# Cross-attention and a gated feed-forward on one core: probabilities turned by DMA, the weights' low parts made once

## The chip, the cores and the metric

One core of a Trainium2 chip runs the whole kernel. The metric is the time of one execution on the device in microseconds; of several runs the median counts. A profiled execution shows when each instruction ran on TensorE (PE, its weight loads PEld), VectorE (DVE), ScalarE (ACT), GpSimd (POOL) and SyncE (SP), whose queue issues most transfers.

## The reference, cut to what matters

```python
x = x + attention(layernorm(x), ctx, ctx)         # 16 batches x 256 tokens x 512; 16 heads of 32; causal
gate = einsum('bsd,hd->bsh', layernorm(x), w_gate)  # 2048 hidden
up = einsum('bsd,hd->bsh', layernorm(x), w_up)
x = x + einsum('bsh,dh->bsd', silu(gate) * up, w_down)
```

In attention the keys and the values are both the context; the softmax runs over the 256 keys with the causal mask. All inputs are float32.

## The kernel before, in words

TensorE works with operands split in a high and a low part, and a product of two such operands is three matmuls: high x high, low x high, high x low. This is done for the scores, for gate and up (L635), for down (L618), and with bf16 and f16 parts for probabilities x values (L577).

**Passes.** The work is a pipeline over pairs of batches. In one pass the attention of a pair (32 heads) runs beside the feed-forward of the pair before. FIRST does 16 heads and no feed-forward, SECOND 32 heads beside the feed-forward of one batch, six MIDDLE passes 32 heads beside that of two batches, LAST_HEADS the last 16 heads beside two batches, LAST only the feed-forward of the last batch. A pass has 38 ticks of three parts; each engine's `run` walks through ticks and parts in the same order, so the order of the instructions on each engine is written out by hand. With four token tiles a tick has 15 products of the feed-forward (MM_TICK), in the order of `feed_forward_order`.

**Attention of head t.** Scores go to PSUM in part 0 of tick t (L553); VectorE masks them and finds the maximum (L734); ScalarE takes the exponentials in part 1 (L901). One tick later TensorE turns the 128x384 probabilities in three transposes into `pt_ps` (L563), ScalarE copies the scaled f16 high part (L931), VectorE makes the low part from PSUM (L753). Another tick later TensorE multiplies by the values (L577) and VectorE collects the head (L763); after every fourth head it divides by the sums and adds into `x_att` (L772, L780). The lags are LAG_T = 1 and LAG_V = 2.

**Stacks.** Every four ticks TensorE turns queries and keys of four heads (L526), ScalarE and VectorE split them (L914, L742), and `fill_stack` on SyncE copies 12 pieces within SBUF into `stacks` (L398), three for each head j of the four.

**Weights.** FIRST loads all weights and keeps rounded high parts in SBUF (`gu_hi`, `dn_hi`). The low parts don't fit: in every pass SyncE loads the full weights again, one of 16 gate/up tiles or 8 down groups of 512 KB at a time (`gu_raw`, `dn_raw`, L405, L408), and GpSimd subtracts the high part (`gu_lo` L1044, `dn_lo` L1050). In LAST VectorE does so for the gate and up tiles (L817). GpSimd also makes the low part of the hidden values (L1036), small powers for the norms (L1011, L1016) and parts of the values.

**Feed-forward.** After the 12 matmuls of gate tile j ScalarE takes tanh (L956) and VectorE the product (L787), which frees the one gate bank; after up VectorE multiplies (L795), ScalarE copies the high part (L960) and GpSimd makes the low part. The norms for the next pass stand at the end of a pass: VectorE writes `y_in` (L723) and TensorE turns it (L591). `x_in` is normed at L697. The end of a pass stores the result and SyncE waits for it (L469).

The few lines that the steps of the prediction touch:

```python
mm = pe.transpose(pt_ps[:, n * P:(n + 1) * P], probs[:, t % 2, n * P:(n + 1) * P], ident[:])   # L563
act.activation(pt_hi[:, t % 2, :], pt_ps[:, 0:3 * P], ACT.Copy, scale=P_SCALE)                 # L931
pool.tensor_tensor(gu_lo[:, j % 2].rearrange("p u k n -> p (u k n)"), raw,                     # L1044
sp.wait_ge(out_stored, 16 * (tokens(i - 1, step.fed[-1]) + 1))                                 # L468
```

## Time and profile before

| | |
|---|---|
| median of 3 runs | 1479.05 us (1478.34 to 1484.25) |
| the profiled execution, its own time | 1483.65 us |
| its span | 1481.5 us |
| busy: PE, DVE, POOL, ACT | 95%, 69%, 51%, 38% of the span |
| transfers | 216.06 MB, mean 146 GB/s |
| mean granted TensorE clock | 0.993 |

The span goes from the first to the last instruction; the execution's own time holds what lies around it. Busy time is the union of an engine's instructions. A matmul's record is longer than its turn on the engine, since matmuls are pipelined; the distance from one start to the next is what one costs. "Idle before" is the time in which the engine had nothing, with what ended it.

### The profile page before, as it was taken

The page shows a single profiled execution, that of the slowest core. Times are in us where ns is not written, and L with a number is a line of the kernel's source. Part 1 is how long each engine was busy: PE and PEld are TensorE (multiplying, and loading weights), DVE is VectorE, ACT ScalarE, POOL GpSimd, SP SyncE. Part 2 cuts the span into 40 slices and gives each one's busy share as a digit, 9 for nine tenths or more (in the row PEclk, how much of TensorE's full clock was granted, in tenths as well). Part 3 has the DMA queues.
Part 4 walks back from the last instruction along what each step waited for, and adds up shares of the span by engine and source line. Part 5 has one row for each costly group of instructions (what it writes and reads, how often), then busy time and mean ns, then how long its engine had stood idle before and what let it go on. Part 6 is the DMA issues. An engine that isn't in the chain of part 4 may idle for free.

```text
span 1481.5 us, 24585 instructions
## 1 busy us (share of the span) xinstructions
PE 1407.0 (95%) x8256; PEld 1144.8 (77%) x8256; DVE 1027.1 (69%) x2618; ACT 559.6 (38%) x1229; POOL 758.7 (51%) x453
## 2 busy tenths in 40 slices
PE   6798879999999999999999999999999999999998
PEld 5687767777777877787777787787777787778787
DVE  5779967777587766778667776777667776664466
ACT  5445424433344423443244433344244442431111
POOL 1156644554554554464555455445545555546555
PEclk9999989999999999999999999999999999999999
DMA  7675636353453435434363444635354353532363
GB/s 256 220 222 156 177 117 191 105 155 104 136 185 114 145 103 186 144 118 143 103 207 109 142 134 134 179 110 156 93 179 147 114 154 99 185 99 85 107 206 114
DMA packets 103306, 216.06 MB, mean 146 GB/s; under 512 B 16656, under 2 KB 47376, under 8 KB 102288
## 3 DMA queue, kind: packets, MB, share of 16 engines
q1 hardware_dynamic: 99728, 201.92, 44.4%
q10 hardware_dynamic: 3456, 12.58, 2.4%
q8 instruction: 68, 1.11, 0.3%
q14 instruction: 54, 0.44, 0.1%
HBM read 150.99 MB, written 8.39 MB: 108 GB/s over the span
## 4 chain that ended last, share of the span: by engine, by line
PE 66%; DVE 10%; issue 7%; DMA 6%; POOL 6%; SPq 5%; ACT 1%; DVEq 0%; POOLq 0%; ACTq 0%
PE down_ps L618 18%; PE up_ps L635 16%; PE gate_ps L635 16%; PE pt_ps L563 4%; DMA gu_raw<-gu_dram 4%; SPq L398 4%; PE pv_ps L577 3%; POOL gu_lo L1044 3%; PE score_ps L553 3%; DMA out_dram<-x_ffn 2%; DVE y_in L723 2%; PE turn_ps L526 2%; POOL dn_lo L1050 2%; DVE x_in L697 2%; PE score_ps L547 1%
## 5 line engine op out<-in xcount | busy, mean ns | idle before, releaser
L1044 POOL TENSOR_TENSOR gu_lo<-gu_raw,gu_hi 128x1024 fp32r<-128x1024 f32 x121 | 292.5, 2417 | 185.1 <-DMA gu_raw<-gu_dram 184.3
L1036 POOL TENSOR_TENSOR h_lo<-h_full,h_hi 128x512 fp32r<-128x512 f32 (+1 forms) x144 | 180.5, 1254 | 205.8 <-ACT h_hi L960 204.9
L931 ACT ACTIVATE pt_hi<-pt_ps 128x384 f16<-128x384 f32 x256 | 125.2, 489 | 316.7 <-PE pt_ps L563 315.1
L635 PE MATMUL gate_ps<-yt_hi,gu_hi 128*128 128x512 f32 (+1 forms) x576 | 218.3, 379 | 14.6 <-POOL gu_lo L1044 7.2
L1050 POOL TENSOR_TENSOR dn_lo<-dn_raw,dn_hi 128x1024 fp32r<-128x1024 f32 x72 | 173.3, 2407 | 106.5 <-PE down_ps L618 99.8
L734 DVE CUSTOM_DVE_ANT_0 probs<-score_ps,mask 128x128 f32<-128x128 f32 (+1 forms) x512 | 161.5, 352 | 90.0 <-PE score_ps L553 83.3
L635 PE MATMUL gate_ps<-yt_lo,gu_hi 128*128 128x512 f32 (+1 forms) x576 | 220.7, 383 | 0.0
L635 PE MATMUL gate_ps<-yt_hi,gu_lo 128*128 128x512 f32 (+1 forms) x576 | 220.2, 382 | 0.0
L635 PE MATMUL up_ps<-yt_lo,gu_hi 128*128 128x512 f32 (+1 forms) x576 | 220.1, 382 | 0.0
L635 PE MATMUL up_ps<-yt_hi,gu_lo 128*128 128x512 f32 (+1 forms) x576 | 219.8, 382 | 0.0
L635 PE MATMUL up_ps<-yt_hi,gu_hi 128*128 128x512 f32 (+1 forms) x576 | 215.8, 375 | 3.9 <-DVE h_full L795 3.9
L901 ACT ACTIVATE probs<-probs,neg_max 128x128 f32<-128x128 f32 (+1 forms) x512 | 204.5, 447 | 27.5 <-DVE neg_max L734 27.5
L960 ACT ACTIVATE h_hi<-h_full 128x512 fp32r<-128x512 f32 (+1 forms) x144 | 84.1, 584 | 331.2 <-DVE h_full L795 330.5
L618 PE MATMUL down_ps<-dn_hi,h_hi 128*128 128x512 f32 x498 | 200.6, 403 | 2.4 <-DVE x_ffn L808 1.6
L618 PE MATMUL down_ps<-dn_lo,h_hi 128*128 128x512 f32 x498 | 202.5, 407 | 0.0
L618 PE MATMUL down_ps<-dn_hi,h_lo 128*128 128x512 f32 x498 | 201.1, 404 | 0.0
L808 DVE TENSOR_TENSOR x_ffn<-x_ffn,down_ps 128x512 f32<-128x512 f32 x233 | 158.8, 682 | 59.7 <-PE down_ps L618 58.5
L753 DVE SCALAR_TENSOR_TENSOR pt_lo<-pt_ps,pt_hi 128x384 f16<-128x384 f32 x256 | 141.5, 553 | 56.2 <-ACT pt_hi L931 54.5
L787 DVE SCALAR_TENSOR_TENSOR h_full<-h_full,gate_ps 128x512 f32<-128x512 f32 (+1 forms) x144 | 90.1, 626 | 80.5 <-ACT h_full L956 80.5
L635 PEld LDWEIGHTS gate_ps<-yt_hi,gu_hi 128*128 128x128 f32 x576 | 109.8, 191 | 34.0 <-issue 11.3
L563 PE MATMUL pt_ps<-ident,probs 128*128 128x128 f32 x768 | 132.8, 284 | 2.5 <-ACT probs L901 1.9
L563 PEld LDWEIGHTS pt_ps<-ident,probs 128*128 128x128 f32 x768 | 100.7, 145 | 36.3 <-issue 5.1
(97 smaller groups left out, 2462.3 us busy)
## 6 DMA issues: line engine op xcount, KB each, us to landing
gu_raw<-gu_dram SPq DMA_DIRECT2D x128, 512.0 KB, 3.5
stacks<-split SPq DMA_DIRECT2D x720, 64.0 KB, 2.0
dn_raw<-dn_dram SPq DMA_DIRECT2D x72, 512.0 KB, 3.6
x_in<-x_dram SPq DMA_DIRECT2D x16, 512.0 KB, 5.2
ctx_in<-ctx_dram SPq DMA_DIRECT2D x16, 512.0 KB, 7.4
out_dram<-x_ffn SPq DMA_DIRECT2D x30, 256.0 KB, 4.4
x_att<-x_dram SPq DMA_DIRECT2D x7, 1024.0 KB, 6.0
x_ffn<-x_att SPq DMA_DIRECT2D x7, 1024.0 KB, 4.9
```

The lines of the kernel that those rows point to most:

```text
L563: mm = pe.transpose(pt_ps[:, n * P:(n + 1) * P], probs[:, t % 2, n * P:(n + 1) * P], ident[:])
L618: mm = pe.matmul(down_bank(a, b, step)[:], (h_lo if term == 1 else h_hi)[:, hh, b * P:(b + 1) * P], dn_lo[:, hh] if term == 2 else dn_hi[: ...
L635: mm = pe.matmul((gate_ps, up_ps)[u][:, columns(step)], gu_lo[:, a % 2, u, k] if term == 2 else gu_hi[:, a, u, k], (yt_lo if term == 1 els ...
L734: dve.tensor_tensor_reduce(probs[:, t % 2, lo:hi], score_ps[:, tile * 2 * P:tile * 2 * P + hi - lo], mask[:, m:], -SCALE, -NEG, ALU.add, A ...
L753: dve.scalar_tensor_tensor(out=pt_lo[:, t % 2, :], in0=pt_ps[:, 0:3 * P], scalar=P_SCALE, in1=pt_hi[:, t % 2, :], op0=ALU.mult, op1=ALU.su ...
L787: dve.scalar_tensor_tensor(out=hf, in0=hf, scalar=1.0, in1=gate_ps[:, columns(step)], op0=ALU.add, op1=ALU.mult).then_inc(gate_free, 1)
L808: dve.tensor_tensor(x, x, down_bank(k, tile, step)[:], ALU.add).then_inc(down_free, 1)
L901: act.activation(p, p, ACT.Exp, bias=neg_max[:, t % 2, tile:tile + 1], scale=-1.0).then_inc(exp_done, 1)
L931: act.activation(pt_hi[:, t % 2, :], pt_ps[:, 0:3 * P], ACT.Copy, scale=P_SCALE).then_inc(pt_hi_done, 1)
L1036: pool.tensor_tensor(h_lo[:, j % per, columns(step)], h_full[:, j % 2, columns(step)], h_hi[:, j % per, columns(step)].bitcast(F32), ALU.s ...
L1044: pool.tensor_tensor(gu_lo[:, j % 2].rearrange("p u k n -> p (u k n)"), raw, gu_hi[:, j].bitcast(F32).rearrange("p u k n -> p (u k n)"), A ...
L1050: pool.tensor_tensor(dn_lo[:], dn_raw[:], dn_hi[:, per * k:per * (k + 1)].bitcast(F32), ALU.subtract).then_inc(dn_lo_done, 1)
```

## The change

- The probabilities are no longer turned on TensorE. ScalarE's high part and VectorE's low part are now made from `probs` in SBUF, before the turn and in the tick of the scores (parts 1 and 2), side by side in `p_parts`. SyncE turns both with one transposing DMA per head, 128 x 768 f16 values, into `pt`; both have PT = 3 buffers. TensorE multiplies by the values three ticks after the scores, in part 1, when that DMA has landed.
- `fill_stack` is spread: in the tick after the turn of queries and keys SyncE issues the three transfers of head 0 and ScalarE those of head 2; a tick later SyncE those of head 1 and ScalarE those of head 3.
- In SECOND GpSimd makes the low parts as before, and SyncE stores each in DRAM; GpSimd waits for that store before it writes the buffer again. From the first MIDDLE pass on SyncE loads the low parts from there, three buffers for gate/up, two for down, each when TensorE has done with the buffer. GpSimd and VectorE make no low part of a weight after SECOND.
- The second pair of norms at the end of a pass is moved by one or two parts.

The diff, cut to its core:

```diff
-LAG_T, LAG_V = 1, 2
+LAG_V = 3
+PT = 3
...
-Y_STATS = {(18, 2): 0, (19, 2): 1, (33, 2): 2, (34, 0): 3}
-Y_MOMENTS = {(20, 0): 0, (34, 0): 1}
+Y_STATS = {(18, 2): 0, (19, 2): 1, (34, 1): 2, (34, 2): 3}
+Y_MOMENTS = {(20, 0): 0, (34, 2): 1}
 Y_RSTD = Y_MOMENTS
-Y_NORM = {(30, 1): 0, (32, 1): 1, (34, 2): 2, (35, 1): 3}
-Y_TURNED = {(31, 0): 0, (33, 0): 1, (35, 1): 2, (36, 0): 3}
+Y_NORM = {(30, 1): 0, (32, 1): 1, (35, 0): 2, (35, 2): 3}
+Y_TURNED = {(31, 0): 0, (33, 0): 1, (35, 2): 2, (36, 1): 3}
...
+GU_LO, DN_LO = 3, 2
...
-        gu_lo = sb("gu_lo", [P, 2, 2, kd, P], F32R)
-        dn_lo = sb("dn_lo", [P, per, dim], F32R)
+        gu_lo = sb("gu_lo", [P, GU_LO, 2, kd, P], F32R)
+        dn_lo = sb("dn_lo", [P, DN_LO, per, dim], F32R)
+        gu_lo_dram = nc.dram_tensor("gu_lo_dram", (h_tiles, P, 2 * kd * P), F32, kind="Internal").ap()
+        dn_lo_dram = nc.dram_tensor("dn_lo_dram", (groups, P, per, dim), F32, kind="Internal").ap()
...
+        p_parts = sb("p_parts", [P, PT, 2, 3 * P], F16)
+        pt = sb("pt", [P, PT, 6, P], F16)
...
+        def fill_from(engine, i, g, j):
+
+            for r, parts in enumerate((slice(0, 3, 2), slice(0, 4, 3), slice(1, 3, 1))):
+                engine.dma_start(stacks[HD * r:HD * r + HD, g % 2, j, :, :].bitcast(F32),
+                                 split[HD * j:HD * j + HD, parts, :].bitcast(F32)).then_inc(stack_loaded[g % 2][j], 16)
...
-                for j in range(4):
-                    for r, parts in enumerate((slice(0, 3, 2), slice(0, 4, 3), slice(1, 3, 1))):
-                        sp.dma_start(stacks[HD * r:HD * r + HD, g % 2, j, :, :].bitcast(F32),
-                                     split[HD * j:HD * j + HD, parts, :].bitcast(F32)).then_inc(stack_loaded[g % 2][j], 16)
+                fill_from(sp, i, g, 0)
...
+            def keep_gu_lo(j):
+
+                sp.wait_ge(gu_lo_done, j + 1)
+                sp.dma_start(gu_lo_dram[j], flat(gu_lo[:, j % 2].bitcast(F32))).then_inc(gu_lo_stored[j % 2], 16)
...
+                elif n >= GU_LO:
+                    sp.wait_ge(up_done, h_tiles + n - GU_LO + 1)
+                b, _ = gu_lo_use(i, j)
+                sp.dma_start(flat(gu_lo[:, b].bitcast(F32)), gu_lo_dram[j]).then_inc(gu_lo_loaded[b], 16)
...
+            def turn_probs(i, t):
+                n = heads(i, t)
+                sp.wait_ge(p_lo_done, n + 1)
+                if n >= PT:
+                    sp.wait_ge(pv_done, n - PT + 1)
+                sp.dma_start_transpose(pt[:, n % PT], p_parts[:, n % PT].rearrange("p a n -> p (a n)")
+                                       ).then_inc(pt_loaded[n % PT], 16)
+
             def attention(i, t, step):
+                if t - 1 in step.heads:
+                    turn_probs(i, t - 1)
                 if t == 8 and step.batches >= 1:
                     load_batch(i, 1)
                 if t == 24 and step.batches == 2:
                     load_batch(i, 2)
-                if fill_at(t, step) is not None and not direct(i, fill_at(t, step)):
-                    fill_stack(i, fill_at(t, step))
+                if filled_at(i, t - 1, step) is not None:
+                    fill_stack(i, filled_at(i, t - 1, step))
+                if filled_at(i, t - 2, step) is not None:
+                    fill_from(sp, i, filled_at(i, t - 2, step), 1)
...
+                        if kind == "up" and step is SECOND:
+                            if a + 2 < h_tiles:
+
+                                keep_gu_lo(a + 2)
+                            if a + 4 < h_tiles:
+                                load_gu(a + 4)
+                            if a + 2 == h_tiles:
...
+                        if kind == "up" and step is not SECOND:
+                            load_gu_lo(h_tiles * (i - 2) + a + GU_LO)
...
+                        if kind == "down" and b == step.fed[-1] and step is not SECOND:
+                            load_dn_lo(groups * (i - 2) + a + DN_LO)
...
-            def turn_probs(i, t):
-
-                pe.wait_ge(exp_done, 2 * heads(i, t) + 2)
-                if not none(heads(i, t)):
-                    pe.wait_ge(pt_lo_done, heads(i, t))
-                for n in range(3):
-                    mm = pe.transpose(pt_ps[:, n * P:(n + 1) * P], probs[:, t % 2, n * P:(n + 1) * P], ident[:])
-                mm.then_inc(pt_done, 1)
...
-                pe.wait_ge(pt_lo_done, heads(i, t) + 1)
+                pe.wait_ge(pt_loaded[heads(i, t) % PT], turns(heads(i, t)))
...
-                                           part[:, t % 2, b * P:(b + 1) * P],
+                                           pt[:, heads(i, t) % PT, 3 * part + b],
...
+                        buffer, count = gu_lo_use(i, a)
+                        pe.wait_ge(gu_lo_loaded[buffer], count)
...
-                        if part == 1 and t - LAG_T in step.heads:
-                            turn_probs(i, t - LAG_T)
-                        if part == 2 and t - LAG_V in step.heads:
+                        if part == 1 and t - LAG_V in step.heads:
                             values(i, t - LAG_V)
...
-                    dve.wait_ge(pt_done, heads(i, t) - 1)
+                    dve.wait_ge(p_lo_done, heads(i, t) - 1)
...
-                dve.wait_ge(pt_hi_done, heads(i, t) + 1)
-                dve.scalar_tensor_tensor(out=pt_lo[:, t % 2, :], in0=pt_ps[:, 0:3 * P], scalar=P_SCALE,
-                                         in1=pt_hi[:, t % 2, :], op0=ALU.mult, op1=ALU.subtract
-                                         ).then_inc(pt_lo_done, 1)
+                dve.wait_ge(p_hi_done, heads(i, t) + 1)
+                dve.scalar_tensor_tensor(out=p_parts[:, heads(i, t) % PT, 1, :], in0=probs[:, t % 2], scalar=P_SCALE,
+                                         in1=p_parts[:, heads(i, t) % PT, 0, :], op0=ALU.mult, op1=ALU.subtract
+                                         ).then_inc(p_lo_done, 1)
...
-                        if part == (2 if step.fed else 1) and t - LAG_T in step.heads:
-                            split_probs_lo(i, t - LAG_T)
+                        if part == 2 and t in step.heads:
+                            split_probs_lo(i, t)
...
-                        if part == 2 and t - LAG_V in step.heads:
+                        if part == 1 and t - LAG_V in step.heads:
                             collect_head(i, t - LAG_V)
...
-                                if step is LAST and a + 2 < h_tiles:
-                                    weights_gu_lo(i, a + 2, step)
...
+            def fill_stack(i, g):
+
+                act.wait_ge(turn_lo_done, fill_use(i, g) + 1)
+                if not none(fills(i, g - 1)):
+
+                    act.wait_ge(scores_done, heads(i, 4 * (g - 1)))
+                fill_from(act, i, g, 2)
...
-                act.wait_ge(pt_done, heads(i, t) + 1)
-                if not none(heads(i, t) - 1):
-
-                    act.wait_ge(pv_done, heads(i, t) - 1)
-                act.activation(pt_hi[:, t % 2, :], pt_ps[:, 0:3 * P], ACT.Copy, scale=P_SCALE
-                               ).then_inc(pt_hi_done, 1)
+                n = heads(i, t)
+                act.wait_ge(exp_done, 2 * n + 2)
+                if n >= PT:
+
+                    act.wait_ge(pt_loaded[n % PT], turns(n - PT))
+                act.activation(p_parts[:, n % PT, 0, :], probs[:, t % 2], ACT.Copy, scale=P_SCALE
+                               ).then_inc(p_hi_done, 1)
 
...
-                        if part == 1 and t - LAG_T in step.heads:
-                            split_probs_hi(i, t - LAG_T)
                         if part == 1 and t in step.heads:
                             exponentials(i, t)
+                            split_probs_hi(i, t)
...
+                        if part == 2 and filled_at(i, t - 1, step) is not None:
+                            fill_stack(i, filled_at(i, t - 1, step))
+                        if part == 2 and filled_at(i, t - 2, step) is not None:
+                            fill_from(act, i, filled_at(i, t - 2, step), 3)
...
-                                if step is not LAST:
-
-                                    pool.wait_ge(up_done, h_tiles * (i - 1) + a + 1)
-                                    weights_gu_lo(i, a + 2, step)
-                            if kind == "down" and b == step.fed[-1] and (step is not LAST or a + 1 < groups):
+                                if step is SECOND and a + 2 < h_tiles:
+
+                                    pool.wait_ge(up_done, a + 1)
+                                    pool.wait_ge(gu_lo_stored[a % 2], 16 * (a // 2 + 1))
+                                    weights_gu_lo(a + 2)
+                            if kind == "down" and b == step.fed[-1] and step is SECOND and a + 1 < groups:
 
                                 pool.wait_ge(down_done, sums(i, a, b, step) + 1)
```

## Rows read from the trace of the kernel before

**Rows 1.** Page, part 1: busy us (share of span) xinstructions.

```profile
PE 1407.0 (95%) x8256; PEld 1144.8 (77%) x8256; DVE 1027.1 (69%) x2618; ACT 559.6 (38%) x1229; POOL 758.7 (51%) x453
```

**Rows 2.** Windows by pass: us, busy of each engine, clock, DMA share, GB/s.

```profile
0.00:78.40 78.40, 55.38 (x274) 45.91 (x274) 51.41 (x149) 39.29 (x75) 18.03 (x23) 1.00 0.69 238
78.40:212.20 133.80, 114.04 (x881) 102.84 (x881) 110.94 (x304) 59.97 (x148) 79.28 (x52) 0.94 0.54 162
212.20:1254.60 1042.40, 1017.95 (x5859) 811.74 (x5857) 738.08 (x1922) 405.44 (x888) 540.32 (x313) 1.00 0.46 139
1254.60:1405.90 151.30, 149.77 (x769) 120.21 (x768) 79.03 (x184) 42.07 (x87) 80.76 (x43) 1.00 0.38 120
1405.90:1481.50 75.60, 69.84 (x481) 64.13 (x480) 47.60 (x63) 12.84 (x32) 40.27 (x24) 1.00 0.47 160
```

**Rows 3.** Timeline of PE: start us, us, line, operation, idle before.

```profile
643.33 0.40 PE L635 MATMUL gate_ps<-yt_lo,gu_hi 128*128 128x512 f32 x1
643.56 0.49 PE L563 MATMUL pt_ps<-ident,probs 128*128 128x128 f32 x3
643.81 0.49 PE L635 MATMUL gate_ps<-yt_hi,gu_lo 128*128 128x512 f32 x1
644.13 0.39 PE L618 MATMUL down_ps<-dn_hi,h_hi 128*128 128x512 f32 x1
```

**Rows 4.** Chain of waits by line: 0 to 78.4, 78.4 to 212.2, 212.2 to 1254.6.

```profile
by line: PE score_ps L547 24.4%; issue 17.4%; PE pt_ps L563 11.0%; PE turn_ps L526 6.8%; DMA x_in<-x_dram 5.3%; PE pv_ps L577 5.1%; DVE y_in L723 4.9%; DVE x_in L697 2.7%; DVE in_stats L681 2.5%; DVE probs L734 1.9%; DVE stacks L742 1.8%; P
...
by line: issue 10.2%; PE gate_ps L635 9.1%; PE down_ps L618 7.9%; PE up_ps L635 7.7%; DVE heads_out L772 6.5%; SPq L398 5.9%; DVE y_in L723 4.8%; POOL gu_lo L1044 3.5%; PE pt_ps L563 3.5%; DVE probs L734 3.5%; DMA dn_raw<-dn_dram 2.8%; DVE 
...
by line: PE down_ps L618 19.0%; PE up_ps L635 17.3%; PE gate_ps L635 16.6%; issue 6.3%; DMA gu_raw<-gu_dram 5.0%; PE pt_ps L563 4.3%; SPq L398 4.3%; PE pv_ps L577 3.7%; POOL gu_lo L1044 3.7%; PE score_ps L553 3.1%; DMA out_dram<-x_ffn 2.3%;
```

**Rows 5.** Timeline, all engines, around a gap of PE at 372.5.

```profile
371.93 2.37 POOL L1050 TENSOR_TENSOR dn_lo<-dn_raw,dn_hi 128x1024 fp32r<-128x1024 f32 x1
372.00 2.57 DVE L723 TENSOR_SCALAR y_in<-x_att,y_moments,y_rstd 128x512 f32<-128x512 f32 x1 [0.21 <-POOL y_rstd L1016]
...
374.63 0.66 PE L591 MATMUL pt_ps<-ident,y_in 128*128 128x128 f32 x4 [1.75 <-DVE y_in L723]
...
375.70 0.53 DVE L723 TENSOR_SCALAR y_in<-x_att,y_moments,y_rstd 128x512 f32<-128x512 f32 x1
```

**Rows 6.** Groups by line, 212.2 to 1254.6: busy us, mean ns, idle before.

```profile
L1044 POOL TENSOR_TENSOR gu_lo<-gu_raw,gu_hi 128x1024 fp32r<-128x1024 f32 x96 | 232.3, 2419 | 170.0 <-DMA gu_raw<-gu_dram 169.3
...
L635 PE MATMUL gate_ps<-yt_hi,gu_hi 128*128 128x512 f32 x385 | 154.7, 402 | 7.0 <-POOL gu_lo L1044 5.4 <-DVE h_full L787 1.5
...
L1050 POOL TENSOR_TENSOR dn_lo<-dn_raw,dn_hi 128x1024 fp32r<-128x1024 f32 x49 | 117.8, 2404 | 38.6 <-PE down_ps L618 38.5
L753 DVE SCALAR_TENSOR_TENSOR pt_lo<-pt_ps,pt_hi 128x384 f16<-128x384 f32 x192 | 106.1, 552 | 39.9 <-ACT pt_hi L931 38.3
...
L787 DVE SCALAR_TENSOR_TENSOR h_full<-h_full,gate_ps 128x512 f32<-128x512 f32 x96 | 65.8, 686 | 48.6 <-ACT h_full L956 48.6
...
L956 ACT ACTIVATE h_full<-gate_ps 128x512 f32<-128x512 f32 x96 | 56.9, 593 | 68.9 <-PE gate_ps L635 68.9
...
L780 DVE TENSOR_TENSOR x_att<-x_att,heads_out 128x256 f32<-128x256 f32 x48 | 38.8, 808 | 2.1
...
L723 DVE TENSOR_SCALAR y_in<-x_att,y_moments,y_rstd 128x512 f32<-128x512 f32 x24 | 31.1, 1295 | 1.2 <-POOL y_rstd L1016 1.2
```

**Rows 7.** Timeline of SP's queue: one load; the 12 issues of one stack.

```profile
409.44 7.67 SPq L398 DMA_DIRECT2D stacks<-split  x12
...
632.62 0.33 SPq L405 DMA_DIRECT2D gu_raw<-gu_dram  x1
```

**Rows 8.** Page, part 6, DMA issues: KB each, median us to landing.

```profile
gu_raw<-gu_dram SPq DMA_DIRECT2D x128, 512.0 KB, 3.5
stacks<-split SPq DMA_DIRECT2D x720, 64.0 KB, 2.0
```

**Rows 9.** Waits of SP's queue: us in total, times, longest.

```profile
SPq L469 <- DMA out_dram<-x_ffn: 30.3, 8, 4.1
```

More of the change, by code:

```diff
@@ L245, in heads, with turns @@
             return H_PAIR * i + t - HEADS
+        def turns(n):
+            return 16 * (n // PT + 1)
         def fills(i, g):
@@ L342, in pieces_at, with raw_gu, gu_lo_use, dn_lo_use @@
             return [n for n in range(pieces) if t == FIRST.heads[0] + 2 * n // 3]
-        def raw_gu(i, j, step):
-            if step in (SECOND, LAST):
-                if j % 2 == 1:
-                    spare = x_ffn[:, 0:2] if step is SECOND else x_in[:]
-                    return (spare.rearrange("p t d -> p (t d)"), gu_spare_loaded,
-                            16 * ((0 if step is SECOND else h_tiles // 2) + j // 2 + 1))
-                count = (0 if step is SECOND else h_tiles // 2 + h_tiles * (i - 2)) + j // 2 + 1
-            else:
-                count = h_tiles // 2 + h_tiles * (i - 2) + j + 1
-            return gu_raw[:].rearrange("p u k n -> p (u k n)"), gu_loaded, 16 * count
-        def later(i, j, step):
-            if j < h_tiles:
-                return i, j, step
-            return i + 1, j - h_tiles, {FIRST: SECOND, SECOND: MIDDLE, MIDDLE: MIDDLE, LAST_HEADS: LAST}[step]
+        def raw_gu(j):
+            if j % 2 == 1:
+                return x_ffn[:, 0:2].rearrange("p t d -> p (t d)"), gu_spare_loaded, 16 * (j // 2 + 1)
+            return gu_raw[:], gu_loaded, 16 * (j // 2 + 1)
+        def gu_lo_use(i, j):
+            n = h_tiles * (i - 2) + j
+            return n % GU_LO, 16 * (n // GU_LO + 1)
+        def dn_lo_use(i, k):
+            n = groups * (i - 2) + k
+            return n % DN_LO, 16 * (n // DN_LO + 1)
+        def gu_lo_buffer(i, j):
+            return j % 2 if i == 1 else gu_lo_use(i, j)[0]
+        def dn_lo_buffer(i, k):
+            return 0 if i == 1 else dn_lo_use(i, k)[0]
+        def flat(weights):
+            return weights.rearrange("p u k n -> p (u k n)")
         def hi_weights(n):
@@ L495, in run @@
                     attention(i, t, step)
-                    feed_forward(i, t - 1, step)
-                feed_forward(i, TICKS - 1, step)
+                    if t >= late:
+                        feed_forward(i, t - late, step)
+                for t in range(TICKS - late, TICKS):
+                    feed_forward(i, t, step)
                 store(i, step)
```

144 lines of the change are left out of this document (87 added, 57 removed).

## The prediction

> **What bounds the kernel now.** I read the shares of busy time first: TensorE is busy 95% of the span [rows 1]. Then the span cut at the first gate matmul of each pass: 78 us of opening (FIRST), 134 us (SECOND), 1042.4 us for six MIDDLE passes (173.7 us each), 151 us (LAST_HEADS), 76 us (LAST) [rows 2]. In the MIDDLE passes TensorE works 1017.95 of 1042.4 us, so they last as long as its list of matmuls plus 24.4 us, 4.1 us a pass, of idle time. VectorE there has 71% and GpSimd 52%. SECOND is different: TensorE is idle for 19.8 us of it, VectorE for 22.9.
>
> So two questions count: what leaves TensorE's list, and what makes its idle time. For the first I read TensorE in order of time [rows 3]: a 512-column product follows the last one after 0.23 us; the three turns of a head's probabilities hold the engine from 643.56 to 643.81, and the product after them takes 0.32. A head's turns cost 0.25 + 0.09 = 0.34 us. For the second I read all engines around the long gaps [rows 5]. At 372.00 VectorE begins y_in, just after GpSimd has begun a low part; it ends with that low part, 2.57 us later, and TensorE, which needs y_in, stands until 374.63. The next y_in, with GpSimd idle, takes 0.53. Over the MIDDLE passes y_in has a mean of 1295 ns, more than twice that; the additions into x_att, whose operands also all lie in SBUF, have 808 for 256 columns. VectorE's low part of the probabilities, with one operand in PSUM, has only 552 for 384 columns [rows 6]. So GpSimd's low parts hold VectorE, and VectorE then holds TensorE.
>
> **The change part by part.**
>
> Turns leave TensorE. 0.34 us x 32 heads = 10.9 us off a MIDDLE pass, 5.4 off LAST_HEADS with 16 heads. The chain of waits gives the turns only 4.3% of the six passes, 7.5 us each, since it runs through transfers and GpSimd for part of the way [rows 4]. I take 10.9, because the engine is 98% busy whichever way the chain is drawn; 7.5 is the lower end.
>
> GpSimd loses its low parts after SECOND: 96 + 49 operations of 2.4 us in the MIDDLE passes [rows 6], 350 us of its 540 there. The split of the hidden values is most of what is left. The holds on VectorE shrink with it; of the 4.1 us of idle time I take 3.3 back. Bounds: 0 to 4.1.
>
> The transfers replace like with like: 24 loads of 512 KB a pass, as before. Three gate/up buffers and two down buffers ask for a part two or more steps ahead, and such a load lands in 3.5 us [rows 8], less than one step of 24 products (5.5 us). Nothing on the path; without that cover, the 5.4 us that the gate matmuls waited for GpSimd's low parts in all six passes is the nearest price [rows 6].
>
> The new DMA on SyncE moves 128 x 768 values of two bytes, 197 KB, and no row shows its kind. Its hold on the queue is bounded by issues that the trace has [rows 7]: 0.33 us, if it costs what a 512 KB load does; 7.7 us, if it costs by contiguous pieces (a stack transfer, 64 KB in at most 64 pieces, takes 7.67/12 = 0.64 us, and this one has 768 pieces). By bytes it is 3 x 0.64 = 1.9 us, which I take, since the stack transfer too goes from SBUF to SBUF. The rest of SyncE's work in a MIDDLE pass is then 48 stack issues (31 us), 24 loads (8), some eight others (3) and a wait of 30.3/8 = 3.8 us for the stores [rows 9]: 45 us. With 32 x 1.9 = 61 that is 106 us of a pass of 161. It lies beside the other work.
>
> Its wait, for the head's low part, stands ahead of the stack issues and weight loads on that queue; they have a tick or more in hand. Latency: the low part is made in the last third of a tick and TensorE wants the turned block eight thirds later, 11.3 us at 4.25 us a tick. SyncE may be a tick late (4.25), issues for 1.9, and a landing takes 2.0 to 3.5 [rows 8]: 8 to 10 us, so hidden, with little over. If it is late, value products wait, then VectorE's sums behind them.
>
> Half of the stack issues go to ScalarE: 6 x 0.64 = 3.8 us every four ticks, in blocks of 1.9. Behind a block stand tanh and the hidden split, and the next gate product waits for tanh and VectorE. Between one gate and the next lie at least 12 products (2.8 us) and some attention; tanh with the product after it takes 1.3 [rows 6]. A block can use up that room. VectorE, for its part, now waits for ScalarE's high part of the same tick, which comes after two exponentials, where it had a tick for that before; gate and hidden products queue behind that wait. Bounds for both: 0, to every one of 16 blocks held, 30 us a pass. I take 2.
>
> A MIDDLE pass: -10.9 - 3.3 + 2.0 = -12.2; six: -73.2. LAST_HEADS: -5.4, and 0.6 of its 1.5 us of idle time: -6. LAST: low parts on VectorE vanish, 2 of 5.8 idle us (the rest is the final store): -2.
>
> SECOND: the chain gives the turns 3.5% of 134 us, 4.7 us. Against it, the low part of the probabilities now reads two operands from SBUF, the form that was held up. GpSimd is busy 59% of SECOND, half an operation is 1.2 us, so up to 0.59 x 1.2 x 32 = 23 us on VectorE, most of it in idle time; I take 6.7. Stores of the low parts go beside loads. Net +2 (-8 to +12). FIRST: turns are 11.0% of the chain, 8.6 us; one more tick until the last values and a landing cost 3, and 3.1 MB more on transfers already busy 0.69 cost 4: -2 (-8 to +4).
>
> Sum: -73.2 - 6 - 2 + 2 - 2 = -81 us. The profiled execution took 1483.65 us (span 1481.5), so 1402 by its own time; it stands 4.6 above the median of the runs, 1479.05, from which the same sum gives **1398 us**, my forecast.
>
> **Rivals.**
>
> *The turning DMA is the bound (slower).* SyncE takes it in order, 32 a pass. Above (173.7 - 45)/32 = 4.0 us each, SyncE is slower than today's pass. At 5 us a MIDDLE pass is 205 us and SECOND 213: some 190 + 80 us more, about 1750. For it: 7.7 us is inside the bounds. Against: the bytes speak for 1.9. The Trainium skill, "VectorE: DVE Perf Modes", section "The three transpose paths", gives 1309 ns for one 128x128 block turned by DMA against 390 on TensorE; by that rule the six blocks, if they go one after the other, would need 7.9 us a head, 251 us a pass, and the sum would end beyond 2000 us; no row shows whether blocks overlap.
>
> *In-order queues eat half.* ScalarE's blocks and VectorE's same-tick wait cost 8 us a pass, not 2: a pass saves 6, in all about 44 us: 1435. For it: 1.9 us blocks against about 1.5 of room. Against: only half of the ticks have one.
>
> *All holds vanish.* No new wait, idle time gone, SECOND at -8, FIRST at -8: 1365 to 1370. Against: GpSimd's hidden split stays and now meets an operation with two SBUF operands.
>
> *The turns don't leave the path:* value products wait for the landing as long as the turns took: within 0.5% of 1479, which is about what a measurement of this kernel can tell from no change.
>
> **How the numbers follow.** Forecast 0.50; half eaten 0.19; all holds vanish 0.12; turns stay 0.04; DMA the bound 0.15. Faster by over 0.5%: 0.50 + 0.19 + 0.12 = 0.81; same 0.04; slower 0.15. The range reaches down to the third rival and up past the second: 1364 to 1452. It leaves out the slow rival and the turns that stay.
>
> **What would show it.** Right: no turns of probabilities on TensorE; MIDDLE passes of 160 to 163 us; y_in and x_att near 0.5 us; GpSimd without low parts after SECOND; SyncE's turning DMA under 3.6 us and value products not waiting for it. Wrong: TensorE idle over 6 us a pass on value, gate or score products, released by a transfer, by tanh, or by SyncE; VectorE's low part of the probabilities near 1 us in SECOND.

## The result and the profile after the change

The changed kernel takes 1439.87 us (median of 4 runs, 1436.85 to 1443.48) against 1478.69 for the kernel before: ratio 0.9732, 95% interval 0.9697 to 0.9766. The profiled execution took 1436.85 with a span of 1434.9. So 39 us were gained where 81 were forecast; the time lies in the range, far above the forecast.

Page, part 1, of the kernel after; it answers to [rows 1]:

```profile
PE 1325.8 (92%) x7488; PEld 1077.9 (75%) x7488; DVE 957.2 (67%) x2604; ACT 592.2 (41%) x1229; POOL 328.5 (23%) x275
```

768 matmuls, three for each of 256 heads, are gone, and GpSimd has less than half of its work. Windows of the kernel after, cut like [rows 2] at the first gate matmul of each pass (same columns):

```profile
0.00:82.87 82.87, 44.12 (x226) 35.74 (x226) 48.73 (x149) 41.05 (x75) 15.97 (x23) 1.00 0.88 258
82.87:239.88 157.01, 113.64 (x784) 100.57 (x785) 117.24 (x304) 64.20 (x148) 76.88 (x50) 0.88 1.02 261
239.88:1216.08 976.20, 954.93 (x5284) 760.53 (x5282) 691.00 (x1922) 429.76 (x888) 200.33 (x168) 0.99 0.77 188
1216.08:1363.03 146.95, 144.81 (x721) 117.17 (x720) 75.18 (x184) 44.39 (x87) 23.56 (x19) 0.99 0.53 142
1363.03:1434.93 71.90, 68.30 (x481) 63.85 (x479) 25.07 (x49) 12.81 (x32) 11.75 (x16) 1.00 0.47 169
```

| pass | before | after | change | forecast |
|---|---|---|---|---|
| FIRST | 78.4 | 82.9 | +4.5 | -2 |
| SECOND | 133.8 | 157.0 | +23.2 | +2 |
| six MIDDLE | 1042.4 | 976.2 | -66.2 | -73.2 |
| LAST_HEADS | 151.3 | 147.0 | -4.3 | -6 |
| LAST | 75.6 | 71.9 | -3.7 | -2 |

The later passes did nearly what was forecast. The early ones give back 28 us, SECOND most of it, and there the transfer engines' share went from 0.54 to 1.02. The table compares two single executions, which lie 46.6 us apart where the medians lie 38.8 apart: the profiled one before was above its median, the one after below. Some 8 us of the table's gain come from that, and no window shows where.

Groups by line of the kernel after over the six MIDDLE passes (busy us, mean ns, idle before and its releaser), to be held against [rows 6]:

```profile
L723 PE MATMUL gate_ps<-yt_hi,gu_hi 128*128 128x512 f32 x385 | 157.1, 408 | 10.3 <-DVE h_full L873 10.3
...
L1122 POOL TENSOR_TENSOR h_lo<-h_full,h_hi 128x512 fp32r<-128x512 f32 x96 | 127.5, 1329 | 496.3 <-ACT h_hi L1043 496.3
...
L839 DVE SCALAR_TENSOR_TENSOR p_parts<-probs,p_parts 128x384 f16<-128x384 f32 x192 | 116.7, 608 | 52.8 <-ACT p_parts L1014 51.1
...
L866 DVE TENSOR_TENSOR x_att<-x_att,heads_out 128x256 f32<-128x256 f32 x48 | 20.4, 426 | 2.1
...
L809 DVE TENSOR_SCALAR y_in<-x_att,y_moments,y_rstd 128x512 f32<-128x512 f32 x24 | 17.6, 735 | 2.2 <-POOL y_rstd L1102 1.2 <-PE pt_ps L671 0.9
```

That GpSimd held VectorE shows in what shrinks now that GpSimd has less to do: y_in from 1295 to 735 ns, the addition into x_att from 808 to 426, with the same shapes. The low part of the probabilities, now with both operands in SBUF, is at 608. In SECOND, where GpSimd still makes the weights' low parts, the same line stands at 955 (groups by line, SECOND):

```profile
L839 DVE SCALAR_TENSOR_TENSOR p_parts<-probs,p_parts 128x384 f16<-128x384 f32 x32 | 30.6, 955 | 14.6 <-ACT p_parts L1014 14.4
```

The new DMA: the view of its line over the whole span (issue time minimum, median and maximum in ns; then landing in us).

```profile
L501 SPq DMA_TRANSPOSE pt<-p_parts x256: 1211/1257/6083, 17.4 to 1283.3; - x128
...
DMA to landing us min/median/max: 2.7/4.0/12.7
```

The same view for SECOND alone:

```profile
L501 SPq DMA_TRANSPOSE pt<-p_parts x32: 1211/1354/2244, 87.0 to 218.5; - x32
...
DMA to landing us min/median/max: 2.8/5.2/9.1
```

An issue holds SyncE for 1.26 us, within the bounds of 0.33 to 7.7 and below the 1.9 taken. It lands in 4.0 us at the median, in SECOND in 5.2, and at worst there in 9.1. The rival in which this DMA is the bound needed over 4.0 us an issue, so it is out.

### The profile page after: what moved, and what is told of

Same layout as the page of the kernel before. It is cut to its first block, busy times and chain, and to the rows that moved or that the text cites. A ratio compares the mean times of both kernels' runs of the same rounds, so it can differ in the third digit from the quotient of the medians.

```text
span 1434.9 us, 23005 instructions
## 1 busy us (share of the span) xinstructions
PE 1325.8 (92%) x7488; PEld 1077.9 (75%) x7488; DVE 957.2 (67%) x2604; ACT 592.2 (41%) x1229; POOL 328.5 (23%) x275
## 4 chain that ended last, share of the span: by engine, by line
PE 79%; DVE 6%; DMA 4%; issue 3%; SPq 3%; ACT 2%; ACTq 2%; POOL 1%; DVEq 0%
PE gate_ps L723 22%; PE down_ps L702 22%; PE up_ps L723 22%; PE pv_ps L657 4%; PE score_ps L642 3%; ACTq L400 2%; PE turn_ps L615 2%; DMA stacks<-split 2%; DMA pt<-p_parts 2%; SPq L400 1%; SPq L501 1%; ACT probs L975 1%; DVE x_ffn L894 1%; PE score_ps L636 1%; DMA x_in<-x_dram 1%
## 5 line engine op out<-in xcount | busy, mean ns | idle before, releaser
L1122 POOL TENSOR_TENSOR h_lo<-h_full,h_hi 128x512 fp32r<-128x512 f32 (+1 forms) x144 | 172.2, 1196 | 702.5 <-ACT h_hi L1043 702.4
L975 ACT ACTIVATE probs<-probs,neg_max 128x128 f32<-128x128 f32 (+1 forms) x512 | 210.6, 450 | 228.5 <-DVE neg_max L820 198.7
L723 PE MATMUL gate_ps<-yt_hi,gu_hi 128*128 128x512 f32 (+1 forms) x576 | 221.9, 385 | 17.8 <-DVE h_full L873 16.7
L839 DVE SCALAR_TENSOR_TENSOR p_parts<-probs,p_parts 128x384 f16<-128x384 f32 x256 | 165.0, 645 | 83.9 <-ACT p_parts L1014 81.6
L723 PE MATMUL up_ps<-yt_lo,gu_hi 128*128 128x512 f32 (+1 forms) x576 | 214.1, 372 | 0.0
L702 PE MATMUL down_ps<-dn_lo,h_hi 128*128 128x512 f32 x498 | 197.1, 396 | 0.0
L657 PEld LDWEIGHTS pv_ps<-v_parts,pt 128*128 128x128 f16 x1536 | 79.9, 101 | 98.4 <-issue 79.9
L657 PE MATMUL pv_ps<-v_parts,pt 128*128 128x99 bf16 x1536 | 119.1, 216 | 32.5 <-issue 16.7
L1014 ACT ACTIVATE p_parts<-probs 128x384 f16<-128x384 f32 x256 | 134.2, 524 | 10.5 <-DMA pt<-p_parts 2.4
L849 DVE TENSOR_REDUCE heads_out<-pv_ps 128x66 f32<-128x198 f32 x256 | 92.1, 360 | 62.2 <-PE pv_ps L657 61.3
L723 PEld LDWEIGHTS gate_ps<-yt_lo,gu_hi 128*128 128x128 f32 x576 | 113.3, 197 | 15.7
```

The lines of the kernel that those rows point to most:

```text
L657: mm = pe.matmul(pv_ps[:, tile * 3 * VP:(tile + 1) * 3 * VP], pt[:, heads(i, t) % PT, 3 * part + b], v_parts[:, keys, t % HEADS].rearrange ...
L702: mm = pe.matmul(down_bank(a, b, step)[:], (h_lo if term == 1 else h_hi)[:, hh, b * P:(b + 1) * P], dn_lo[:, dn_lo_buffer(i, a), hh] if te ...
L723: mm = pe.matmul((gate_ps, up_ps)[u][:, columns(step)], gu_lo[:, gu_lo_buffer(i, a), u, k] if term == 2 else gu_hi[:, a, u, k], (yt_lo if ...
L839: dve.scalar_tensor_tensor(out=p_parts[:, heads(i, t) % PT, 1, :], in0=probs[:, t % 2], scalar=P_SCALE, in1=p_parts[:, heads(i, t) % PT, 0 ...
L849: dve.tensor_reduce(heads_out[:, :, t % 4, :], pv_ps[:, 0:6 * VP].rearrange("p (q a v) -> p q v a", q=2, a=3), AX.X, ALU.add).then_inc(pv_ ...
L975: act.activation(p, p, ACT.Exp, bias=neg_max[:, t % 2, tile:tile + 1], scale=-1.0).then_inc(exp_done, 1)
```

## The experiments

Each kernel is the changed one but for what its diff shows (cut where "..." stands). Times are medians, ratios are to runs of the kernel before on the same chip. A profile is one execution: the changed one and those of experiments 1, 4, 5, 9 and 10 run the same instructions in FIRST, and it took between 82.9 and 86.4 us in them, the changed kernel's being the lowest. So a difference of some 3 us in one pass of one profile says little. SECOND, with the same instructions, took 157.0 in the changed kernel's profile and 158.0 in that of experiment 4.

**1. Fewer stores (e1).** First theory: in SECOND the transfer engines are the bound. The stores of 21 of 24 low parts are left out; the later loads read the tiles that were stored, so most low parts are those of another tile. With a store go its transfer, its issue on SyncE and GpSimd's wait for it.

```
 def keep_gu_lo(j):
     sp.wait_ge(gu_lo_done, j + 1)
+    if j > 1:
+        sp.sem_inc(gu_lo_stored[j % 2], 16)
+        return
...
```

> Leaves out 21 of the 24 stores of low parts in SECOND (kept: gate/up tiles 0 and 1, down group 0); every later load reads one of these, so the loads' number and size are unchanged and the later products take wrong low parts. Theory A (the 16 transfer engines bound SECOND: share 1.02 over 157 us, some 160 us of transfers, of which the stores are about 1.5 us each): SECOND falls from 157 to 128-142 us, its DMA share below 0.97, MIDDLE stays at 162-163 us, the whole 15 to 28 us faster than the changed kernel. Rival B (SECOND is bound by waits in order: VectorE's low part of the probabilities at 955 ns and ScalarE's blocks of stack issues): SECOND stays within 4 us of 157.

Measured: 1440.16, ratio 0.9746 (0.9727 to 0.9765). Window of SECOND:

```profile
86.25:239.89 153.64, 113.59 (x784) 100.96 (x785) 119.42 (x304) 64.08 (x148) 74.48 (x49) 0.88 0.80 189
```

The transfer engines' share fell from 1.02 to 0.80 and SECOND by only 3.4 us, as the rival had it. The transfers alone are not the bound. TensorE's waits in SECOND (us in total, times, longest):

```profile
PE score_ps L648 <- DVE neg_max L826: 13.8, 9, 2.8
...
PE pv_ps L663 <- DMA pt<-p_parts: 1.5, 1, 1.5
```

In the changed kernel these two are 9.7 and 5.7 us (experiment 5): the wait for the turned block nearly went, and the scores' wait for VectorE grew. The turned block now lands in 4.3 us at the median, where it was 5.2.

**2. Half of the turn (e2).** Only the high part is turned, the values use it twice; the low part is left out of the result.

```
-sp.dma_start_transpose(pt[:, n % PT], p_parts[:, n % PT].rearrange("p a n -> p (a n)")
+sp.dma_start_transpose(pt[:, n % PT, 0:3], p_parts[:, n % PT, 0]
```

> The turning DMA takes only the high part (128x384), TensorE multiplies the high part twice; the low part is made and not used. All instructions stay, half the bytes of each turning DMA go. Theory A: 0.65 to 0.75 us of all 16 engines less a head; SECOND falls by 12 to 25 us, FIRST by 2 to 4, MIDDLE by 0 to 2 each since it isn't bound by transfers: 15 to 35 us in all. Rival B: the queues hold the same number of issues and waits, so SECOND stays within 4 us of 157.

Measured: 1436.43, ratio 0.9731 (0.9689 to 0.9773). Window of SECOND, in an execution 8.7 us above the median of this kernel:

```profile
88.80:247.33 158.53, 116.84 (x785) 103.55 (x785) 122.90 (x304) 64.15 (x148) 74.75 (x49) 0.86 0.84 233
```

The transfer engines' share fell to 0.84. Half of the bytes of the turns bring nothing that the times can show, where the first theory wanted 15 to 35 us, so it fell a second time.

**3. The early heads turned on TensorE (e3).** The 48 heads of FIRST and SECOND go back to TensorE, their low part reads PSUM; the other 208 heads keep the DMA.

```
+BY_PE = 48
...
+if part == 1 and t - 1 in step.heads and heads(i, t - 1) < BY_PE:
+    turn_probs(i, t - 1)
...
```

> The 48 heads of FIRST and SECOND are turned on TensorE as before the change (three transposes, parts made from PSUM), the other 208 by DMA. Theory A: transfers of SECOND fall to about 110 us, so it takes 128-138 us; FIRST 78-81; the rest as in the changed kernel: 22 to 32 us faster than it, about 1410 us, a ratio to the kernel before of 0.950 to 0.958. Rival B: some gain too, since the low part reads PSUM again, but ScalarE's blocks stay: SECOND 145 us or more.

Measured: 1421.96, ratio 0.9635 (0.9615 to 0.9655): 18 us better than the change. FIRST took 82.2 us; the window of SECOND:

```profile
82.20:224.16 141.96, 116.31 (x880) 106.43 (x881) 102.15 (x304) 59.07 (x148) 73.88 (x49) 0.93 0.75 238
```

SECOND lies between the two expectations (128 to 138, 145 or more). The turn by DMA, with all that hangs on it, costs it 15 of its 23 us; FIRST keeps 3.8 us of loss without it.

**4. GpSimd kept busy (e5).** 24 spare subtractions of a low part's size in each pass after SECOND; nobody reads their result.

```
+if step.fed and step is not SECOND:
+    pool.wait_ge(up_done, h_tiles * (i - 1) + a + 1)
+    spare_work(a)
...
```

> GpSimd does 24 spare subtractions of 128x1024 in each MIDDLE pass, LAST_HEADS and LAST, where the low parts of the weights stood before; nobody waits for them. Theory of the holds: VectorE's additions into x_att go from 426 to 700 ns or more, y_in from 735 to over 1100, its low part of the probabilities from 608 to 800 or more, TensorE's idle time in a MIDDLE pass from 3.5 to 5-9 us: 12 to 40 us slower in all. Rival C (GpSimd's share of the port cost nothing that counts): within 5 us.

Measured: 1521.80, ratio 1.0301 (1.0274 to 1.0328), slower than the kernel before, and 82 us above the changed kernel where at most 40 were expected. The window of the six MIDDLE passes, and VectorE's low part in them (groups by line):

```profile
244.35:1295.32 1050.97, 983.44 (x5284) 775.72 (x5282) 797.45 (x1922) 429.56 (x888) 549.05 (x312) 0.97 0.70 175
```

```profile
L841 DVE SCALAR_TENSOR_TENSOR p_parts<-probs,p_parts 128x384 f16<-128x384 f32 x192 | 182.2, 949 | 56.7 <-ACT p_parts L1016 55.8
```

A MIDDLE pass took 1050.97/6 = 175.2 us, 12.5 more than without the spare work: 7.7 of these are idle time of TensorE, 4.8 longer busy time, at a granted clock of 0.97 where it was 0.99. The low part went from 608 to 949, near the 955 that SECOND has. y_in and the additions into x_att rose to 1044 and 529, less than the 1100 and 700 expected. The holds are real, and dear.

**5. A shorter GpSimd in SECOND (e7).** Its subtractions there cover an eighth of the columns after the first of each buffer; the rest of those low parts is left out. Waits, loads, stores and turns stay.

```
-pool.tensor_tensor(flat(gu_lo[:, j % 2]), raw, flat(gu_hi[:, j].bitcast(F32)), ALU.subtract
+c = slice(0, 2 * kd * P if j < 2 else 2 * kd * P // 8)
+pool.tensor_tensor(flat(gu_lo[:, j % 2])[:, c], raw[:, c], flat(gu_hi[:, j].bitcast(F32))[:, c], ALU.subtract
```

> Leaves out seven eighths of GpSimd's subtractions in SECOND (all but the first ones of each buffer), so most low parts of the weights are wrong or old; every wait, store, load and DMA turn stays. Theory (GpSimd's holds on VectorE set SECOND): SECOND falls from 157 to 138 to 146 us, the low part of the probabilities takes some 600 ns in it in place of 955, the whole is 1422 to 1430 us. Rival 1 (the longer chain from scores over SyncE to the values, or ScalarE's stack blocks): SECOND stays at 153 to 159, the whole at 1435 to 1441. Rival 2 (the short subtractions also end sooner and TensorE waited for the weights' low parts themselves): SECOND falls, but the waits of the gate matmuls for GpSimd are what goes and the low part's mean stays near 955 ns.

Measured: 1436.17, ratio 0.9718 (0.9696 to 0.9741). Window of SECOND, then TensorE's waits in it (us in total, times, longest), first of this kernel:

```profile
85.58:237.32 151.74, 114.00 (x785) 100.65 (x785) 94.12 (x304) 63.89 (x148) 33.31 (x49) 0.88 1.02 263
```

```profile
PE pv_ps L657 <- DMA pt<-p_parts: 17.4, 7, 3.5
PE pv_ps L657 <- issue: 6.8, 4, 3.2
...
PE score_ps L642 <- DVE neg_max L820: 2.1, 3, 1.3
```

and of the changed kernel:

```profile
PE score_ps L642 <- DVE neg_max L820: 9.7, 7, 2.7
PE pv_ps L657 <- issue: 9.2, 2, 6.2
PE pv_ps L657 <- DMA pt<-p_parts: 5.7, 7, 1.7
```

The holds went: VectorE is busy 94 us in place of 117, the low part back at 559 ns, the scores' wait for VectorE 2.1 us in place of 9.7. SECOND still fell by only 5.3, to a time between the expectations: the value products now wait for the turned block, 17.4 us in place of 5.7. One wait took the place of the other, the mirror of experiment 1. Neither theory alone stood.

**6. All stack issues on SyncE (e6).**

```
+fill_from(sp, i, g, 2)
...
+fill_from(sp, i, filled_at(i, t - 2, step), 3)
...
-    fill_stack(i, filled_at(i, t - 1, step))
...
-    fill_from(act, i, filled_at(i, t - 2, step), 3)
```

> All twelve stack transfers of a fill are issued by SyncE again, the turning DMAs stay there too. If ScalarE's blocks of three issues delay the chain of the probabilities in SECOND: SECOND falls from 157 by 5 us or more. If GpSimd's holds are the cause: SECOND stays within 4 us of 157. MIDDLE: a head's turn now stands behind blocks of 12 issues (7.7 us by rows 7) on one queue; if it is still hidden by the three ticks' slack MIDDLE stays at 161 to 165, otherwise it grows by up to 8 blocks of 4 us, 195 us. My guess: MIDDLE 165, the whole 1445 to 1470.

Measured: 1479.66, ratio 1.0012 (0.9995 to 1.0029): the whole gain is gone, and the time lies above the 1445 to 1470 expected. SECOND and MIDDLE:

```profile
86.89:255.63 168.74, 118.85 (x784) 104.73 (x785) 121.02 (x304) 64.09 (x148) 74.80 (x49) 0.85 0.90 237
255.63:1259.81 1004.18, 962.35 (x5283) 766.16 (x5282) 697.06 (x1922) 431.59 (x888) 200.82 (x168) 0.98 0.74 183
```

MIDDLE takes 167.4 us a pass (2.4 more than guessed), 4.7 more than in the changed kernel, SECOND 11.7 more; value products wait 17.2 us for the turned block in SECOND and 21.0 in MIDDLE, where it was 5.7 and 2.4. Whether ScalarE's blocks have a part in SECOND's loss this run cannot tell, since it puts longer blocks ahead of the turns. Alone they do not cause it: with them in place and the turns on TensorE SECOND takes 135.7 to 142.0 us (experiments 3, 7, 11). Without the move of half of the issues the change gains nothing.

**7. All heads turned on TensorE (e4)**, by the edit of experiment 3 with `BY_PE = 256` (and the low part in part 2 in FIRST too).

> All heads are turned on TensorE as before the change, the weights' low parts are still made once, half of the stacks still go from ScalarE. By the prediction's terms a MIDDLE pass gets back the 10.9 us of turns and keeps 3.3 us of holds and loses the 2 us of new waits or not: 168 to 173 us; SECOND as with early heads by TensorE, 138 to 146; the whole 1455 to 1490. If instead the holds were worth much more than 3.3 us a pass and the DMA turns brought less than the turns cost: MIDDLE 162 to 167, the whole under 1445.

Measured: 1467.85, ratio 0.9932 (0.9915 to 0.9949). SECOND and MIDDLE:

```profile
83.04:222.27 139.23, 113.74 (x881) 104.39 (x881) 105.04 (x304) 59.40 (x148) 73.76 (x49) 0.95 0.76 242
222.27:1244.90 1022.63, 1010.73 (x5860) 840.40 (x5858) 680.44 (x1922) 401.66 (x888) 198.69 (x168) 1.00 0.46 143
```

A MIDDLE pass takes 170.4 us: as the prediction's terms have it, and not the other expectation.

**8. The same with GpSimd kept busy (e9)**, experiments 4 and 7 together.

> As the one with all heads turned on TensorE, with 24 spare subtractions of GpSimd in each of the passes after SECOND (their result is not used). With the turn by DMA the same spare work cost 12.5 us a MIDDLE pass. Theory (it is the low part of the probabilities with both operands in SBUF, in the same-tick chain, that is held): here that operand comes from PSUM, and the spare work costs at most 5 us a pass over the kernel without it; the whole grows by 10 to 40 us. Rival (what is held is y_in, x_in and the sums, whichever way the probabilities are turned): 9 to 14 us a pass, the whole grows by 70 to 110 us.

Measured: 1512.61, ratio 1.0235 (1.0215 to 1.0255); MIDDLE 1059.06/6 = 176.5, 6.1 more than in experiment 7, between the two expectations. MIDDLE, and the low part, with one operand in PSUM:

```profile
223.46:1282.52 1059.06, 1018.99 (x5860) 842.23 (x5858) 726.07 (x1922) 403.18 (x888) 538.06 (x312) 0.99 0.44 138
```

```profile
L861 DVE SCALAR_TENSOR_TENSOR pt<-pt_ps,pt 128x384 f16<-128x384 f32 x192 | 105.3, 549 | 16.1 <-ACT pt L1042 16.1
...
L829 DVE TENSOR_SCALAR y_in<-x_att,y_moments,y_rstd 128x512 f32<-128x512 f32 x24 | 27.7, 1153 | 2.6 <-PE pt_ps L689 1.4 <-POOL y_rstd L1140 1.2
```

It keeps 549 ns beside the busy GpSimd that takes the SBUF form to 949; y_in is held in both (1153 here, 1044 in experiment 4). By the difference about half of the 12.5 us comes with the turn by DMA and its SBUF operands, half with y_in and its like.

**9. Both cuts in SECOND (e10)**, the edits of experiments 1 and 5 together, with the same parts left out.

> Both cuts at once: 21 of the 24 stores of low parts left out and GpSimd's subtractions in SECOND cut to an eighth after the first of each buffer (most low parts of the weights are wrong or old). Alone they took 3.4 and 5.3 us off SECOND (157.0). Theory (two limits side by side, the transfer engines and the holds by GpSimd, each of which fills SECOND when the other is gone): SECOND falls by clearly more than the sum of 8.7 us, to 138 to 145. Rival 1 (independent small costs that add up): 147 to 150. Rival 2 (the longer same-tick chain itself, with neither at work): 150 to 155.

Measured: 1422.53, ratio 0.9636 (0.9619 to 0.9654). Window of SECOND and TensorE's waits:

```profile
85.43:225.28 139.85, 109.27 (x785) 96.51 (x785) 93.25 (x304) 63.55 (x148) 35.28 (x50) 0.91 0.93 213
```

```profile
PE pv_ps L663 <- DMA pt<-p_parts: 7.5, 4, 2.8
PE score_ps L648 <- DVE neg_max L826: 4.2, 6, 1.1
```

SECOND fell by 17.2 us, twice the 8.7 that the two cuts brought one by one, to what it takes with all turns on TensorE (139.2, experiment 7). Two limits stand side by side, and either fills SECOND when the other goes: taking the holds away is worth 5.3 us beside the stores and 13.8 without them, the stores 3.4 beside the holds and 11.9 without them. A part of this comes over the clock: TensorE's busy time fell by 4.4 us as its granted clock went from 0.88 to 0.91.

**10. The probabilities a tick later in SECOND (e14).** High part, low part and turn move by one tick there, the values stay.

```
+late = 2 if step is SECOND else 1
+if t - late in step.heads:
+    turn_probs(i, t - late)
...
+late = 1 if step is SECOND else 0
+if part == 2 and t - late in step.heads:
+    split_probs_lo(i, t - late)
...
```

> In SECOND alone the high and the low part of the probabilities are made one tick later than the exponentials, and the turning DMA is issued one tick later too, so that ScalarE and VectorE no longer wait for each other within one tick; the values stay three ticks behind the scores, so the turn has a tick less to land. Theory that the same-tick chain sets SECOND: 140 to 150 us. Theory that the chain is not it (holds and transfers): 153 to 165, as the turn then lands later than the values want it.

Measured: 1461.47, ratio 0.9894 (0.9857 to 0.9931). SECOND, and TensorE's waits in it:

```profile
85.44:265.77 180.33, 119.69 (x784) 106.26 (x785) 112.75 (x304) 61.01 (x148) 77.28 (x50) 0.82 0.86 227
```

```profile
PE pv_ps L658 <- DMA pt<-p_parts: 28.0, 13, 5.1
PE pv_ps L658 <- issue: 21.6, 3, 10.9
```

VectorE's wait for ScalarE's high part did fall, from 14.4 to 3.0 us, but what that is worth cannot be seen: a tick less for the turn cost 23 us, more than either theory gave. In SECOND the turn has no tick to spare.

**11. The order of before (e12).** Experiment 7, with the values two ticks behind the scores and the norms at their old ticks: only the weights' low parts and ScalarE's stacks are left of the change.

```
+def lag(step):
+    return (2, 2) if True else (1, LAG_V)
...
-if part == 1 and t - LAG_V in step.heads:
+if part == lag(step)[0] and t - lag(step)[1] in step.heads:
...
```

> All heads turned on TensorE, and the values two ticks behind the scores with the norms' ticks as before the change: what is left of the change is the weights' low parts and ScalarE's half of the stacks. With the new order and TensorE's turns FIRST was 83.0, SECOND 139.2, MIDDLE 170.4. If the later values and norms cost FIRST its 4.5 us: FIRST 77 to 80 here. If not: 82 to 88. MIDDLE 168 to 172; SECOND 134 to 140; the whole 1455 to 1470.

Measured: 1453.56, ratio 0.9849 (0.9832 to 0.9865). FIRST, SECOND and MIDDLE:

```profile
0.00:78.81 78.81, 55.37 (x274) 45.92 (x275) 51.47 (x149) 39.13 (x75) 18.01 (x23) 1.00 0.70 243
78.81:214.55 135.74, 114.17 (x880) 101.96 (x881) 106.40 (x304) 59.34 (x148) 74.06 (x49) 0.95 0.77 248
214.55:1229.85 1015.30, 1011.04 (x5859) 811.65 (x5858) 691.90 (x1922) 404.13 (x888) 195.60 (x168) 1.00 0.46 144
```

All three passes lie in the expected bounds, the whole 1.4 us below its own. Against experiment 7 the order alone is worth 4.2 us in FIRST, 3.5 in SECOND and 1.2 in a MIDDLE pass.

**12. The old order for the early passes alone (e13)**: experiment 3 with `step in (FIRST, SECOND)` as the condition of `lag` and of the norms' ticks.

> The kernel with the heads of FIRST and SECOND turned on TensorE (1422), with values and norms in these two passes at the ticks of before the change. If the order costs FIRST its 4 us and SECOND part of its 8: FIRST 77 to 80, SECOND 136 to 140, the whole 1411 to 1419. If not: 1418 to 1426.

Measured: 1414.09 (1411.25 to 1420.54), ratio 0.9585 (0.9557 to 0.9613): the fastest of all, ahead of both kernels.

```profile
0.00:77.96 77.96, 55.36 (x275) 45.91 (x275) 51.52 (x149) 39.12 (x75) 17.99 (x23) 1.00 0.70 246
77.96:214.21 136.25, 113.98 (x881) 101.72 (x881) 107.05 (x304) 59.33 (x148) 74.07 (x49) 0.95 0.78 246
214.21:1191.50 977.29, 954.12 (x5283) 760.64 (x5282) 690.81 (x1922) 429.74 (x888) 200.09 (x168) 0.99 0.76 188
```

This is what was expected. FIRST and SECOND are those of experiment 11, MIDDLE is that of the change, each within 1.1 us: the parts of the change come apart by pass, and add up.

## Why the prediction was wrong

Of the 42 us that are missing, the windows put 21 on SECOND, 7 on the six MIDDLE passes and 6.5 on FIRST; LAST_HEADS and LAST cancel, and the other 8 are the choice of profiled executions.

**MIDDLE, forecast -12.2 a pass, measured -11.0: nearly right, term by term.** Experiment 11 lies between the two kernels. From before to there TensorE's idle time falls from 24.5 to 4.3 us over six passes, 3.4 a pass: the holds, forecast 3.3 (its busy time falls by 1.2 a pass as well). From there to the change its busy time falls from 1011.0 to 954.9, 9.4 a pass: the turns, forecast 10.9, of which the chain of waits would have given 7.5. And its idle time comes back to 21.3, 2.8 a pass: the new waits, forecast 2. Experiment 7, with 11.9 us of idle time, parts them: 1.3 a pass with the later values and norms, 1.6 with the turn by DMA. Gate products wait 10.3 us for VectorE, where it is 2.5 in experiment 11. One source is a block of issues on ScalarE, here in the timeline of the kernel after:

```profile
409.64 3.79 ACTq L400 DMA_DIRECT2D stacks<-split  x3
...
409.81 3.07 SPq L501 DMA_TRANSPOSE pt<-p_parts  x1
...
413.48 0.80 ACT L975 ACTIVATE probs<-probs,neg_max 128x128 f32<-128x128 f32 x2 [3.27 <-issue]
```

Three issues, priced at 1.9 us from [rows 7], took 3.79 here, beside a turn on SyncE that took 3.07 in place of 1.26. The profile puts 8 waits of the exponentials in six passes, 23.6 us in all, down to issues. Such long issues are rare: the median issue on ScalarE is 0.62 us. How much of the waiting such blocks make was not tried.

**LAST_HEADS and LAST**, -4.3 and -3.7 for -6 and -2: each was off by 1.7, and that the sum is right is luck.

**The step that failed is SECOND's +2**: a hold of up to "23 us on VectorE, most of it in idle time; I take 6.7", with 4.7 of turns against it, "Stores of the low parts go beside loads", and the turn's latency reckoned "hidden, with little over" once, for all passes. The hold is inside its bound: 955 - 559 (experiment 5) = 0.40 us a head, 13 us in SECOND. By experiment 11 the stores and loads without the turn cost SECOND 1.9 us; the later order adds 3.5 (experiment 7), the turn by DMA 17.8 more. Beside the turns the stores, put at nothing, cost 3.4 us with the holds in place and 11.9 without; the holds, put at 6.7, cost 5.3 and 13.8 (experiments 1, 5, 9).

The turn is not hidden there. The sum for the latency took MIDDLE's tick, 4.25 us, which gave 11.3 us for eight thirds of a tick against 8 to 10. SECOND's tick before the change is 133.8/38 = 3.5 us, so eight thirds are 9.4, and the same sum with the rows of after, 3.5 for a late SyncE + 1.35 + 5.2, is 10.1 us at the median: nothing is left over (an estimate, with SyncE a tick late as the prediction took it). The landing was put at 2.0 to 3.5 us, from transfers of other kinds, and took 5.2.

Holds and landing hide each other: where one wait goes, the other grows (experiments 1 and 5), and taking both away gives 17.2 of the 23 us (experiment 9). The low part that starts the turn is itself held up by GpSimd, so both may lie on one way from the scores to the values; that is a reading of the waits, not shown. The prediction had the right warning sign, VectorE's low part near 1 us in SECOND, and gave it a small price.

Nor did TensorE's busy time shrink there. It ran 784 matmuls in 113.64 us where 881 took 114.04 [rows 2]: with more standing between, its granted clock was 0.88, a mean over its two levels of 2.4 and 1.2 GHz, where it had been 0.94. The 4.7 us that the turns were to bring did not come.

**FIRST's -2 failed too**, as a smaller term. TensorE's busy time there did fall, from 55.4 to 44.1 us, but the 8.6 us which the chain gave to the turns did not come back: with the new order FIRST takes 83.0 and 82.2 us with turns on TensorE (experiments 7 and 3), 82.9 to 86.4 with the DMA. The later values and norms cost 4.2 us (78.8 and 78.0 with the old order), where "one more tick" was put at 3. A share of a chain says what stood last, not what follows when it goes.

**The rivals.** "In-order queues eat half" gave 1435, close to the time, but by 8 us in every MIDDLE pass, where only 2.8 were eaten; its number is near for another reason. The range holds the measured time because it reached past this rival, so that it held is luck. With all stacks on SyncE (experiment 6) this rival is nearer the truth: TensorE's idle time in MIDDLE is 1004.2 - 962.4 = 41.8 us there, 6.3 a pass above experiment 11. The DMA as the bound: out, by 1.26 us an issue and 2.4 us of value products' waits for it in all of MIDDLE. "All holds vanish" is out by the idle time that stays, 21.3 us in MIDDLE, and by SECOND; "the turns don't leave the path" by the 38.8 us gained. By the Trainium skill, "VectorE: DVE Perf Modes", section "The three transpose paths", six blocks at 1309 ns each are 7.9 us (an estimate from its figure); the trace has 4.0 from issue to landing for six blocks in one DMA, so that figure does not multiply here.

What stays open: how the hold and the later landing divide the 23 us cannot be told, as they overlap. Without the stores the turned block lands 0.9 us sooner after its issue, so a part of their delay arises behind SyncE's queue; how much they delay it in that queue was not tried apart. The 0 to 3 us that the DMA adds in FIRST are within what one profile can tell.

## What to carry to other kernels

Cost a change pass by pass: the same DMA that is hidden in a pass bound by TensorE is on the path in a short pass with busy transfers, and a kernel may use one way here and the other there, as experiment 12 does. When taking away one suspect moves nothing, look at which wait grew in its place and take away both before dropping either. When work moves to another queue, price its issues by the longest of them as well as by the median.
